# A two-block recommender on eight cores: end norms interleaved, attention product in token layout, a few steps moved

## Chip, cores and metric

One Trainium2 chip, all 8 cores; each core takes 256 of the 2048 sequences and runs the same program. The metric is the device time of the slowest core in microseconds (us), the median of several executions.

## What is computed

```python
seq = (item_emb[input_ids] + pos_emb[None]) * mask
for i in range(2):
    x = _layernorm(seq, ln1_g[i], ln1_b[i]); q = x
    scores = (q @ Wq[i] + bq[i]) @ (seq @ Wk[i] + bk[i]).T / 8
    scores = NEG where the key's row sums to 0, or the key comes later
    attn = softmax(scores) * sign(abs(sum(q)))          # the query flag
    x = attn @ (seq @ Wv[i] + bv[i]) + q
    x = _layernorm(x, ln2_g[i], ln2_b[i])
    x = relu(x @ W1[i] + b1[i]) @ W2[i] + b2[i] + x
    seq = x * mask
return _layernorm(seq, lnf_g, lnf_b)[:, -1, :] @ out_item_emb.T
```

64 tokens a sequence, 64 features, float32; the result is 2048 x 25000. Only the last token of the second block is needed.

## The kernel before

A core works in four passes of 64 sequences. A pass has four lanes of 16 sequences (eight tiles of 128 tokens, tile [128, 512]); lanes 0, 1 are group 0 and lanes 2, 3 group 1. GpSimd (POOL) gathers the 128 tiles of embedding rows one by one and adds the positions (L1079 to L1089), ahead of everything else.

The work is a list of 13 hand-ordered **halves** (`all_halves`, L1040; counted here from H0 to H12). A half interleaves up to four jobs, and TensorE (PE), ScalarE (ACT) and VectorE (DVE) each run their own list for it in program order, waiting on semaphores:

- `first`: block 1 of one group, from its tokens to its softmax weights.
- `second`: the rest of block 1 for the group that was `first` a half earlier: weights times values, residual, norm, the two dense layers.
- `rows` (even halves from H4) and `done` (odd halves from H5): block 2 for the last tokens of a pass, up to the norm called **end norm b** and the step z (L447).
- `end` (H6, H8, H10, H12): mask, the final norm called **end norm c**, the step **fin** (PE turns the hidden vectors, L451; ACT scales them, L460), and **hid** (DVE copies them to where the scoring product reads them, L491).

H4 is first (group 1, pass 1) with second (group 0, pass 1); H5 to H8 go on so through passes 2 and 3, H9 has only second and done, H10 to H12 finish block 2. A pass's scores are 13 **items**: PE multiplies (`multiply`, L496), ACT (DVE in the last 13) empties the PSUM pair (`leave`, L517), SP stores two 250 KB pieces. `spread("bcdegi", 0)` names the points of a half at which one item each stands, in PE's list and in ACT's. Up to item 18 all items use one pair of PSUM banks, so an item waits for the emptying of the item before it. The last 13 items run alone after H12 (the tail).

A norm is `bn_stats` and a chain of 13 small DVE steps (`CHAIN`, L31), most of which wait for the step before. `end_norm` (L462) runs its chain by itself: end c after `first_norm`'s own chain (L915), end b after `scale` (L993).

Weights times values, in `second`: PE turns the weights (L543), ACT copies them to block-diagonal tiles BLK with four instructions of 64 partitions (L709), PE multiplies (L575) with the features on the partitions, DVE adds the residual (L860), PE turns the sum back to tokens (L601), DVE takes its statistics (L853). In PE's list L601 stands behind points b and c and the turn of the normalized tokens of `first` (the **hat turn**, L583). The query flags `qrow` are moved by four DVE copies of 64x8 in the norm chain (L890). PE's fin stands ahead of L575 (L569).

Of the kernel before, what the change touches and what calls it, by code (L numbers as in the profile page):

```python
# [33 lines left out]
def recommender(nc, ids, item_emb, pos_emb, wqT, wkT, wv, w1, w2, cols, rows, out_emb, const, out):  # L34
# [28 lines left out]
    with ctx:  # L63
# [51 lines left out]
        BLK = [sb(f"BLK{v}", [P, TILES, P]) for v in range(WIDE)]  # L115
        VG = sb("VG", [P, LANES, PAIRS, P])
        RES = [VG[:, u].rearrange("p x f -> p (x f)") for u in LN]
# [3 lines left out]
        def S2N(u, n):  # L121
# [78 lines left out]
        dve_steps = (each("cen1", "hat1") + [("qs",), ("qsr",), ("qtok",)] + [("qrow", k) for k in range(4)]  # L200
                     + [(name, v) for v in range(WIDE) for name in ("max", "shift")]
                     + [(name, v) for v in range(WIDE) for name in ("den", "rden", "rq", "prob")]
                     + each("res1", "bn2") + each("cen2", "hat2", "seq2") + [("last", 0), ("last", 1)])
        act_steps = (each("keyT", "qT") + [("kflagT",)] + each("g")
                     + each("v", "exp") + [(h, v) for v in range(WIDE) for h in ("pA", "pB")] + each("yT", "hT", "s2N"))
        pe_steps = each("keyT", "hatT") + [("kflagT",)] + each("g", "v") + [("qs",)] + each("s", "pT", "pv", "xtok", "yT", "h", "o", "s2N")
# [38 lines left out]
        zeros = [bd["m"], bd["w1"], bd["w2"], bdv, bdg, bd["w1b"], bd["w2b"], last_i, G2B, bv3, BLK[0], BLK[1], P2T,  # L245
# [216 lines left out]
        def end_norm(dve, c, k, rows_in):  # L462
            nc.vector.bn_stats(ebn[:], rows_in).then_inc(dve_end, 1)
            dve.wait_ge(dve_end, DE.at(c, "bn" + k))
            for name in CHAIN:
                norm_step(dve, name, {q: es[q][:] for q in es}, lambda i: ebn[:, i:i + 1],
                          dve_end, lambda step: DE.at(c, step + "_" + k))
# [8 lines left out]
        def end_dve(dve, c, step):  # L476
            if step == "b":
                dve.wait_ge(dve_row, DR.at(c, "x2"))
                end_norm(dve, c, "b", X2[:, c, :])
            elif step == "z":  # L480
# [3 lines left out]
            elif step == "c":  # L484
                dve.wait_ge(pe_end, PE.at(c, "z"))
                nc.vector.tensor_scalar(zmE, pr[:, 0:D], last_all[:, c:c + 1], None, ALU.mult).then_inc(dve_end, 1)
                dve.wait_ge(dve_end, DE.at(c, "zm"))
                end_norm(dve, c, "c", zmE)
# [42 lines left out]
        def half_pe(pe, first=None, second=None, rows=None, done=None, end=None, slices={}, table=((), ())):  # L531
# [167 lines left out]
        def half_act(act, first=None, second=None, rows=None, done=None, end=None, slices={}, table=((), ())):  # L699
            def point(name):  # L700
                return slices.get(name, ())
            if second is not None:
                g2, n2 = second
                lanes2 = [(v, g2 * WIDE + v) for v in range(WIDE)]
                for v, u in lanes2:
                    act.wait_ge(pe_g[g2], PL[g2].at(n2, "pT", v))
                    for s in range(2):
                        h = slice(64 * s, 64 * s + 64)
                        nc.scalar.activation(BLK[v][h, :, h], pl[u][h, :].rearrange("p (k i) -> p k i", i=S),  # L709
                                             ACT.Copy).then_inc(act_g[g2], 1)  # L710
# [8 lines left out]
            if end is not None:  # L719
                end_act(act, end, "fin")  # L720
# [449 lines left out]
```

## Time and profile before

| | us |
|---|---|
| median of 3 runs | 442.89 (442.1 to 447.25) |
| the profiled execution, slowest core | 442.45 |
| its span on that core (core 2), first to last instruction | 440.7 |
| spans of the eight cores | 436.4 to 440.7 |
| busy: PE, DVE, POOL, ACT | 298.9, 272.3, 232.3, 174.3 |

All times below are us from the start of core 2's span. A line of the timeline gives start, length, engine, source line, operation, output and inputs, the count, and in brackets the idle time of the engine before it and what ended it. An instruction on PE counts twice where a float32 product is made in two passes.

### The profile page before, as it was taken

To read this page: it belongs to the slowest core of one execution; us is meant where nothing else is said; L and a number is where in the kernel's file an instruction comes from. 1 tells how busy PE (TensorE), PEld (TensorE's weight loads), DVE (VectorE), ACT (ScalarE), POOL (GpSimd) and SP (SyncE) were. 2 spreads that over 40 slices of the span, in tenths; PEclk is the share of its full clock that TensorE was granted. 3 is DMA by queue.
4 is the path that set the end of the run, shared out by engine and by line. 5 is a ranking of instruction groups with operands and counts; after the bars stand their busy time and mean duration, and the time that the engine had idled before them with its cause. 6 is when DMAs were issued, how large, how long until landed. Compare 5 with 4: busy or idle time off the path is not lost.

```text
span 440.7 us, 7111 instructions; the slowest of 8 cores (436.4 to 440.7 us)
## 1 busy us (share of the span) xinstructions
PE 298.9 (68%) x2402; PEld 189.1 (43%) x2402; DVE 272.3 (62%) x1101; ACT 174.3 (40%) x318; POOL 232.3 (53%) x414
## 2 busy tenths in 40 slices
PE   0024394797697697796659879873997947687750
PEld 0013373674574573683436445632572622132210
DVE  7350525777778777969964788679457372624440
ACT  1003144335445434443406455444436633445340
POOL 5888888888888888888887885000000000000000
PEclk9998687689899899988859999987799977889695
DMA  5135102101100000000005235411241451377587
GB/s 146 20 103 198 51 10 95 53 18 41 51 8 14 4 5 7 4 7 5 5 4 145 62 88 131 107 47 23 70 116 50 112 170 46 77 236 210 166 268 234
DMA packets 17498, 35.33 MB, mean 80 GB/s; under 512 B 7247, under 2 KB 9601, under 8 KB 17334
## 3 DMA queue, kind: packets, MB, share of 16 engines
q1 hardware_dynamic: 11296, 26.32, 21.3%
q10 hardware_dynamic: 2070, 7.52, 5.2%
q0 software_dynamic: 4096, 1.04, 1.6%
q8 instruction: 19, 0.31, 0.3%
q14 instruction: 17, 0.14, 0.1%
HBM read 12.42 MB, written 25.60 MB: 86 GB/s over the span
## 4 chain that ended last, share of the span: by engine, by line
PE 34%; POOL 27%; DVE 21%; issue 7%; ACT 5%; DMA 2%; SPq 1%; POOLq 0%; DVEq 0%
POOL s_tokens L1079 17%; PE po L513 7%; POOL s_tokens L1087 5%; POOL s_tokens L1089 5%; PE pl L434 3%; ACT s_outs L527 3%; PE pl L513 3%; PE pl L575 2%; PE pl L614 2%; PE pl L605 2%; PE pm L622 2%; PE pl L682 2%; PE pr L564 2%; DVE s_bn L833 2%; PE pl L687 1%
## 5 line engine op out<-in xcount | busy, mean ns | idle before, releaser
L1079 POOL DMA_INDIRECT s_tokens<-in_item_emb,s_idx_all x128 | 137.4, 1073 | 24.7 <-issue 5.4
L527 ACT ACTIVATE s_outs<-po 128x500 f32<-128x500 f32 (+1 forms) x57 | 31.6, 608 | 52.8 <-PE po L513 51.5
L1087 POOL TENSOR_TENSOR s_tokens<-s_tokens,s_pos 128x64 f32<-128x64 f32 x128 | 47.3, 369 | 3.5
L1089 POOL TENSOR_TENSOR s_tokens<-s_tokens,s_kept_all 128x64 f32<-128x64 f32 x128 | 42.4, 332 | 10.0
L434 PE MATMUL pl<-s_ident,s_work 128*128 128x128 f32 x192 | 31.1, 306 | 17.4 <-DVE s_work L849 7.6
L513 PE MATMUL po<-s_embT,s_hid 64*64 64x500 f32 (+1 forms) x248 | 35.7, 639 | 1.2 <-DVE s_hid L491 0.8
L434 PEld LDWEIGHTS pl<-s_ident,s_work 128*128 128x128 f32 x192 | 23.4, 155 | 28.7 <-issue 14.5
L833 DVE BATCH_NORM_STATS2 s_bn<-s_tokens 128x6 f32<-128x64 f32 x128 | 17.3, 208 | 29.5 <-POOL s_tokens L1089 29.4
L853 DVE BATCH_NORM_STATS2 s_bn<-pl 128x6 f32<-128x64 f32 x128 | 19.1, 214 | 12.6 <-PE pl L434 12.6
L301 PE MATMUL po<-s_ident,s_outs 128*128 128x128 f32 (+1 forms) x100 | 20.1, 364 | 10.0 <-DMA s_outs<-in_out_emb 8.3
L310 ACT ACTIVATE s_embT<-po 128x512 f32<-128x512 f32 (+1 forms) x25 | 14.4, 587 | 27.9 <-PE po L301 16.7
L434 PE MATMUL pl<-s_ident,s_tokens 128*128 128x128 f32 x64 | 11.8, 330 | 20.0 <-POOL s_tokens L1089 20.0
L527 ACT ACTIVATE s_outs<-pl 128x500 f32<-128x500 f32 (+1 forms) x34 | 18.7, 596 | 16.1 <-PE pl L513 13.9
L513 PE MATMUL pl<-s_embT,s_hid 64*64 64x500 f32 (+1 forms) x168 | 24.0, 665 | 0.8 <-DVE s_hid L491 0.8
L682 PE MATMUL pl<-s_work,s_bd_w 128*128 128x512 f32 x32 | 18.3, 699 | 6.0 <-ACT s_work L765 5.8
L750 ACT ACTIVATE s_work<-pl,s_col 128x512 f32<-128x512 f32 x16 | 11.7, 774 | 25.1 <-PE pl L434 25.0
L301 PEld LDWEIGHTS po<-s_ident,s_outs 128*128 128x128 f32 (+1 forms) x100 | 16.2, 191 | 12.1 <-issue 11.5
L709 ACT ACTIVATE s_BLK<-pl 64x512 f32<-64x512 f32 x32 | 18.9, 591 | 6.3 <-issue 3.4
L575 PE MATMUL pl<-s_BLK,s_VG 128*64 128x128 f32 x256 | 21.3, 336 | 0.0
L575 PEld LDWEIGHTS pl<-s_BLK,s_VG 128*64 128x64 f32 x256 | 19.1, 175 | 2.0 <-issue 2.0
L725 ACT ACTIVATE s_work<-pl,s_col 128x512 f32<-128x512 f32 x16 | 11.9, 779 | 19.7 <-PE pl L434 19.7
L634 PE MATMUL pl<-s_work 64*64 64x64 f32 x512 | 19.6, 230 | 0.0
(231 smaller groups left out, 626.2 us busy)
## 6 DMA issues: line engine op xcount, KB each, us to landing
out_scores<-s_outs SPq DMA_DIRECT2D x96, 250.0 KB, 3.6
s_outs<-in_out_emb ACTq DMA_DIRECT2D x12, 512.0 KB
s_tokens<-in_item_emb,s_idx_all POOLq DMA_INDIRECT x128
s_S<-in_const ACTq DMA_DIRECT2D x1, 1025.0 KB, 7.6
out_scores<-s_outs SPq DMA_DIRECT2D x8, 125.0 KB
s_work<-in_ids SPq DMA_DIRECT2D x16, 4.0 KB
s_last_i<-in_ids SPq DMA_DIRECT2D x8, 0.1 KB
s_outs<-in_out_emb ACTq DMA_DIRECT2D x1, 106.0 KB
```

Source lines behind the costliest of these rows:

```text
L301: m = nc.tensor.transpose(po[r % 2][:, a * P:a * P + n], raw[load % RAWS][0:n, at:at + 2, :].rearrange("p a f -> p (a f)"), ident[0:n, 0:n])
L434: m = nc.tensor.transpose(bank[:, x * P:(x + 1) * P], flat(tile, x * P, (x + 1) * P), ident[:])
L513: m = nc.tensor.matmul(banks[b + odd][half * BATCH:half * BATCH + BATCH, 0:w], hid[h, c * BATCH:(c + 1) * BATCH], embT[h, at // 2 + half * ...
L527: m = nc.scalar.activation(to, banks[b + odd][:, 0:w], ACT.Copy)
L575: m = nc.tensor.matmul(pl[u][64 * ab:64 * ab + 64, x * P:(x + 1) * P], VG[:, u, x, D * ab:D * ab + D], BLK[v][:, t, :], start=True, stop=T ...
L634: m = nc.tensor.matmul(pl[u][h, k * S:(k + 1) * S], G[v][h, k * S:(k + 1) * S], KT[u][h, k * S:(k + 1) * S], start=False, stop=(k == TILES ...
L682: nc.tensor.matmul(pl[u][:], bd["w2"][:], KT[u][:], start=True, stop=True).then_inc(pe_g[g2], 1)
L833: m = nc.vector.bn_stats(bn[:, u, 1, t, :], SEQ(n, u)[:, t, :])
L853: m = nc.vector.bn_stats(bn[:, u, 0, t, :], pl[u][:, t * D:(t + 1) * D])
L1079: nc.gpsimd.indirect_dma_start(out=tokens[:, q, t, :], out_offset=None, in_=item_emb, in_offset=bass.IndirectOffsetOnAxis(ap=idx_all[:, i: ...
L1087: nc.gpsimd.tensor_tensor(here, here, pos[:].unsqueeze(1).broadcast_to([P, PER, D]), ALU.add).then_inc(pos_added, 1)
L1089: nc.gpsimd.tensor_tensor(here, here, bc(kept_all[:, j * PER:(j + 1) * PER]), ALU.mult).then_inc(seq_made, 1)
```

## The change

Five edits. (1) The chains of end norms c and b alternate step by step with the chains of `first_norm` and of `second`; the mask and statistics of c now come before the token statistics. (2) PE's and ACT's fin move behind the hat turn. (3) Weights times values is made with the tokens on the partitions: ACT copies the turned weights with one instruction a lane into PT; for each lane PE adds the residual into the same PSUM bank by four products of QT with the identity, then 16 products of 64x64; BLK, L860 and L601 are gone, and the statistics read that bank directly. (4) The four flag copies go to ACT, behind point f. (5) In halves with `end` the items stand at d, e, f, g, i, j instead of b, c, d, e, g, i (in H10 at c instead of b). Two clearings of BLK on POOL are gone too.

```diff
-        def end_norm(dve, c, k, rows_in):
+        def end_bn(dve, c, k, rows_in):
+            dve.wait_ge(*((dve_row, DR.at(c, "x2")) if k == "b" else (dve_end, DE.at(c, "zm"))))
             nc.vector.bn_stats(ebn[:], rows_in).then_inc(dve_end, 1)
...
+        def end_chain(dve, c, k, name):
...
+            norm_step(dve, name, {q: es[q][:] for q in es}, lambda i: ebn[:, i:i + 1],
+                      dve_end, lambda step: DE.at(c, step + "_" + k))
+        def end_hat(dve, c, k, rows_in):
...
@@ half_pe @@
-            if end is not None:
-                end_pe(pe, end, "fin")
             if second is not None:
                 for v, u in lanes2:
-                    pe.wait_ge(act_g[g2], AL[g2].at(n2, "pB", v))
+                    pe.wait_ge(act_g[g2], AL[g2].at(n2, "pT", v))
+                    for x in range(PAIRS):
+                        nc.tensor.matmul(pl[u][:, x * P:(x + 1) * P], QT[u][:, x * P:(x + 1) * P], ident[:],
+                                         start=(x == 0), stop=False, skip_group_check=True)
                     for t in range(TILES):
-                        ab, x = t % 2, t // 2
-                        m = nc.tensor.matmul(pl[u][64 * ab:64 * ab + 64, x * P:(x + 1) * P], VG[:, u, x, D * ab:D * ab + D], BLK[v][:, t, :],
-                                             start=True, stop=True, skip_group_check=True)
+                        for s in range(2):
+                            h = slice(64 * s, 64 * s + 64)
+                            m = nc.tensor.matmul(pl[u][h, t * D:(t + 1) * D], PT[v][h, t * S:(t + 1) * S],
+                                                 VG[h, u].rearrange("p x f -> p (x f)")[:, t * D:(t + 1) * D],
+                                                 start=False, stop=(t == TILES - 1), skip_group_check=True)
                     m.then_inc(pe_g[g2], 1)
             multiply(pe, point("b"))
...
                 nc.tensor.transpose(pr[0:D, 0:P], A2[:], ident[:]).then_inc(pe_row, 1)
+            if end is not None:
+                end_pe(pe, end, "fin")
             multiply(pe, point("c"))
-            if second is not None:
-                for v, u in lanes2:
-                    pe.wait_ge(dve_g[g2], DL[g2].at(n2, "res1", v))
-                    turn(pl[u], RES[u]).then_inc(pe_g[g2], 1)
@@ half_act @@
-                    for s in range(2):
-                        h = slice(64 * s, 64 * s + 64)
-                        nc.scalar.activation(BLK[v][h, :, h], pl[u][h, :].rearrange("p (k i) -> p k i", i=S),
-                                             ACT.Copy).then_inc(act_g[g2], 1)
+                    nc.scalar.activation(PT[v][:], pl[u][:], ACT.Copy).then_inc(act_g[g2], 1)
...
             leave(nc.scalar, point("f"))
+            if first is not None:
+                act.wait_ge(dve_g[g], DL[g].at(n, "qtok"))
+                mine = slice(g * WIDE, (g + 1) * WIDE)
+                for s in range(2):
+                    for ab in range(2):
+                        nc.scalar.activation(st["qrow"][64 * ab:64 * ab + 64, mine, s::2], st["qtok"][64 * s:64 * s + 64, mine, ab::2],
+                                             ACT.Copy).then_inc(act_g[g], 1)
@@ half_dve @@
             def first_norm():
+                if end is not None:
+                    end_dve(dve, end, "c")
                 token_stats(*lanes[0])
+                if end is not None:
+                    end_bn(dve, end, "c", zmE)
                 token_stats(*lanes[1])
                 dve.wait_ge(dve_b[g], n * WIDE + WIDE)
                 for name in CHAIN:
                     norm_step(dve, name, {q: sz[q][:, mine, 1, :] for q in sz}, lambda i: bn[:, mine, 1, :, i],
                               dve_z[g], lambda step: DZ[g].at(n, step))
+                    if end is not None:
+                        end_chain(dve, end, "c", name)
+                if end is not None:
+                    end_hat(dve, end, "c", zmE)
...
+            if second is not None:
+                row_chain(3)
+                row_chain(4)
             if end is not None:
                 end_dve(dve, end, "hid")
             if second is not None:
-                residual(*lanes2[0])
-                row_chain(3)
-                residual(*lanes2[1])
-                row_chain(4)
                 attention_stats(*lanes2[0], chain=5)
...
+            if done is not None:
+                end_bn(dve, done, "b", X2[:, done, :])
             if second is not None:
                 dve.wait_ge(dve_g[g2], DL[g2].at(n2, "bn2", WIDE - 1))
             for name in CHAIN:
...
+                if done is not None:
+                    end_chain(dve, done, "b", name)
...
             if done is not None:
-                end_dve(dve, done, "b")
+                end_hat(dve, done, "b", X2[:, done, :])
@@ all_halves @@
-                half(engine, first=(1, n + 1), second=(0, n + 1), rows=n, end=n - 1, slices=spread("bcdegi", 0))
+                half(engine, first=(1, n + 1), second=(0, n + 1), rows=n, end=n - 1, slices=spread("defgij", 0))
```

H8 and H10 change their points in the same way. Where `first` is missing (H10, H12), end norm c stays a chain by itself, and end norm b in H11 too.

## Rows read from the trace of the kernel before

**Rows 1.** Windows of H5 to H8: length, busy PE, PEld, DVE, ACT, POOL, clock, DMA.
```profile
177.00:214.50 37.50, 28.81 (x248) 21.48 (x246) 31.80 (x127) 14.26 (x26) 32.73 (x57) 0.91 0.03 5
214.50:260.60 46.10, 34.88 (x277) 21.57 (x277) 32.20 (x138) 19.67 (x37) 39.34 (x68) 0.85 0.24 61
260.60:298.20 37.60, 32.99 (x301) 20.63 (x299) 29.00 (x125) 20.26 (x37) 9.43 (x19) 0.95 0.38 97
298.20:342.00 43.80, 33.03 (x280) 19.88 (x277) 29.50 (x134) 20.21 (x39) 0.00 (x0) 0.88 0.26 66
```

**Rows 2.** Timeline: DVE's last wait for tokens; POOL finishing tiles 96 and 128.
```profile
145.12 1.11 DVE L833 BATCH_NORM_STATS2 s_bn<-s_tokens 128x6 f32<-128x64 f32 x8 [3.27 <-POOL s_tokens L1089]
...
209.80 0.29 POOL L1089 TENSOR_TENSOR s_tokens<-s_tokens,s_kept_all 128x64 f32<-128x64 f32 x1
...
270.88 0.29 POOL L1089 TENSOR_TENSOR s_tokens<-s_tokens,s_kept_all 128x64 f32<-128x64 f32 x1
```

**Rows 3.** Timeline of PE, front of H6.
```profile
225.39 0.48 PE L451 MATMUL pr<-s_ident,s_tokens 128*128 128x128 f32 x1 [7.03 <-DVE s_tokens L474]
225.80 3.68 PE L575 MATMUL pl<-s_BLK,s_VG 128*64 128x128 f32 x32
...
231.28 1.22 PE L434 MATMUL pl<-s_ident,s_work 128*128 128x128 f32 x8
...
234.61 1.88 PE L605 MATMUL pl<-s_work,s_bd_m 128*128 128x512 f32 x4
```

**Rows 4.** Window in the front of H6, PE alone: length, busy, granted clock, DMA.
```profile
225.40:231.30 5.90, 5.90 (x42) 0.50 0.03 4
```

**Rows 5.** Timeline of DVE, H6 and H8: z, end chain c, statistics, G2B; two chain steps.
```profile
213.89 0.34 DVE L482 SCALAR_TENSOR_TENSOR s_tokens<-pr,s_col,s_tokens 64x128 f32<-64x128 f32 x1 [0.52 <-PE pr L445]
...
222.26 0.20 DVE L781 TENSOR_TENSOR s_es_sum<-s_ebn 128x1 f32<-128x1 f32 x1
...
224.80 0.15 DVE L469 TENSOR_SCALAR s_es_sum<-s_es_sum 128x1 f32<-128x1 f32 x1
...
234.37 0.36 DVE L853 BATCH_NORM_STATS2 s_bn<-pl 128x6 f32<-128x64 f32 x2 [4.09 <-PE pl L434]
...
247.09 0.28 DVE L986 SCALAR_TENSOR_TENSOR s_G2B<-pm,s_cbias,s_abrow 128x64 f32<-128x64 f32 x1 [1.65 <-PE pm L654]
...
296.98 0.34 DVE L482 SCALAR_TENSOR_TENSOR s_tokens<-pr,s_col,s_tokens 64x128 f32<-64x128 f32 x1 [1.16 <-PE pr L445]
...
323.86 0.17 DVE L800 TENSOR_TENSOR s_sz_tmp<-s_sz_tmp,s_sz_m 128x16 f32<-128x16 f32 x1
...
324.20 0.17 DVE L803 SCALAR_TENSOR_TENSOR s_sz_rho<-s_sz_tmp,s_sz_rho 128x16 f32<-128x16 f32 x1
...
328.45 0.28 DVE L986 SCALAR_TENSOR_TENSOR s_G2B<-pm,s_cbias,s_abrow 128x64 f32<-128x64 f32 x1 [1.20 <-PE pm L654]
```

**Rows 6.** Timeline of PE: L575 and hat turn of H5, an item, a lane's scores.
```profile
182.72 1.97 PE L575 MATMUL pl<-s_BLK,s_VG 128*64 128x128 f32 x32
186.77 1.69 PE L434 MATMUL pl<-s_ident,s_work 128*128 128x128 f32 x8 [2.08 <-DVE s_work L849]
...
270.17 1.07 PE L513 MATMUL po<-s_embT,s_hid 64*64 64x500 f32 x8
...
326.85 1.15 PE L634 MATMUL pl<-s_work 64*64 64x64 f32 x32
```

**Rows 7.** Groups by line and form: busy, mean ns of one, idle before.
```profile
L614 PE MATMUL pl<-s_bdv,s_work 128*128 128x128 f32 x128 | 16.9, 275 | 0.0
L622 PE MATMUL pm<-s_bdg,s_work 128*128 128x2 f32 x128 | 14.8, 246 | 0.0
L725 ACT ACTIVATE s_work<-pl,s_col 128x512 f32<-128x512 f32 x16 | 11.9, 779 | 19.7 <-PE pl L434 19.7
L860 DVE TENSOR_TENSOR s_VG<-pl,s_work 128x512 f32<-128x512 f32 x16 | 10.6, 683 | 4.8 <-PE pl L575 4.8
L890 DVE COPY s_st_qrow<-s_st_qtok 64x8 f32<-64x8 f32 x32 | 6.2, 192 | 0.8
```

More of the change, by code:

```diff
@@ L114, in recommender @@
         QT = [slot(i) for i in (6, 7, 12, 13)]
-        BLK = [sb(f"BLK{v}", [P, TILES, P]) for v in range(WIDE)]
+        PT = [sb(f"PT{v}", [P, 512]) for v in range(WIDE)]
         VG = sb("VG", [P, LANES, PAIRS, P])
-        RES = [VG[:, u].rearrange("p x f -> p (x f)") for u in LN]
         S2 = sb("S2", [P, 2 * LANES, 512])
@@ L199, in recommender @@
         pe_row = sem("pe_row")
-        dve_steps = (each("cen1", "hat1") + [("qs",), ("qsr",), ("qtok",)] + [("qrow", k) for k in range(4)]
+        dve_steps = (each("cen1", "hat1") + [("qs",), ("qsr",), ("qtok",)]
                      + [(name, v) for v in range(WIDE) for name in ("max", "shift")]
                      + [(name, v) for v in range(WIDE) for name in ("den", "rden", "rq", "prob")]
-                     + each("res1", "bn2") + each("cen2", "hat2", "seq2") + [("last", 0), ("last", 1)])
+                     + each("bn2") + each("cen2", "hat2", "seq2") + [("last", 0), ("last", 1)])
         act_steps = (each("keyT", "qT") + [("kflagT",)] + each("g")
-                     + each("v", "exp") + [(h, v) for v in range(WIDE) for h in ("pA", "pB")] + each("yT", "hT", "s2N"))
-        pe_steps = each("keyT", "hatT") + [("kflagT",)] + each("g", "v") + [("qs",)] + each("s", "pT", "pv", "xtok", "yT", "h", "o", "s2N")
+                     + each("v") + [("qrow", k) for k in range(4)] + each("exp") + each("pT", "yT", "hT", "s2N"))
+        pe_steps = each("keyT", "hatT") + [("kflagT",)] + each("g", "v") + [("qs",)] + each("s", "pT", "xtok", "yT", "h", "o", "s2N")
         DZ = [Steps(dve_z[g], norm_steps("") + [("kflag",)]) for g in GR]
@@ L244, in bc @@
             return ap.unsqueeze(2).broadcast_to([ap.shape[0], ap.shape[1], w])
-        zeros = [bd["m"], bd["w1"], bd["w2"], bdv, bdg, bd["w1b"], bd["w2b"], last_i, G2B, bv3, BLK[0], BLK[1], P2T,
+        zeros = [bd["m"], bd["w1"], bd["w2"], bdv, bdg, bd["w1b"], bd["w2b"], last_i, G2B, bv3, P2T,
                  kflag[0], kflag[1], LT, X2]
@@ L476, in end_dve @@
         def end_dve(dve, c, step):
[L477 to L480, printed above, removed]
+            if step == "z":
                 dve.wait_ge(pe_end, PE.at(c, "o"))
@@ L718, in half_act @@
             leave(nc.scalar, point("a"))
-            if end is not None:
-                end_act(act, end, "fin")
             leave(nc.scalar, point("b"))
@@ L730, in half_act @@
                 nc.scalar.activation(rT[:], pr[0:D, 0:P], ACT.Copy).then_inc(act_row, 1)
+            if end is not None:
+                end_act(act, end, "fin")
             leave(nc.scalar, point("c"))
@@ L841, in first_norm @@
                               dve_z[g], lambda step: DZ[g].at(n, step))
+                    if end is not None:
+                        end_chain(dve, end, "c", name)
+                if end is not None:
+                    end_hat(dve, end, "c", zmE)
                 for v, u in lanes:
@@ L885, in query_mask @@
                     nc.vector.tensor_scalar(st["qtok"][:, mine, :], st["qsr"][:, mine, :], gsum[:, 1:2], 0.0, ALU.add, ALU.not_equal).then_inc(dve_g[g], 1)
-                elif step in ("e1", "e2"):
-                    s = 0 if step == "e1" else 1
-                    dve.wait_ge(dve_g[g], DL[g].at(n, "qtok"))
-                    for ab in range(2):
-                        nc.vector.tensor_copy(st["qrow"][64 * ab:64 * ab + 64, mine, s::2],
-                                              st["qtok"][64 * s:64 * s + 64, mine, ab::2]).then_inc(dve_g[g], 1)
             def softmax_weights(v, u):
@@ L914, in half_dve @@
                 first_norm()
-            if end is not None:
+            elif end is not None:
                 end_dve(dve, end, "c")
+                end_bn(dve, end, "c", zmE)
+                for name in CHAIN:
+                    end_chain(dve, end, "c", name)
+                end_hat(dve, end, "c", zmE)
             if done is not None:
@@ L1047, in all_halves @@
                 half(engine, first=(0, n + 1), second=(1, n), done=n - 1)
-                half(engine, first=(1, n + 1), second=(0, n + 1), rows=n, end=n - 1, slices=spread("bcdegi", 0))
+                half(engine, first=(1, n + 1), second=(0, n + 1), rows=n, end=n - 1, slices=spread("defgij", 0))
             half(engine, first=(0, LAST), second=(1, LAST - 1), done=LAST - 2, slices=spread("abcdehj", 6))
-            half(engine, first=(1, LAST), second=(0, LAST), rows=LAST - 1, end=LAST - 2, slices=spread("bcdegi", ITEMS))
+            half(engine, first=(1, LAST), second=(0, LAST), rows=LAST - 1, end=LAST - 2, slices=spread("defgij", ITEMS))
             half(engine, second=(1, LAST), done=LAST - 1, slices=spread("abcdehj", ITEMS + 6))
-            half(engine, rows=LAST, end=LAST - 1, slices=spread("bdfghi", 2 * ITEMS))
+            half(engine, rows=LAST, end=LAST - 1, slices=spread("cdfghi", 2 * ITEMS))
             half(engine, done=LAST, slices=spread("abcdefj", 2 * ITEMS + 6))
```

12 lines of the change are left out of this document (3 added, 9 removed).

## The prediction

> **What bounds the kernel now.** I read first which wait for tokens is the last, then a table of windows cut at the halves, then the timelines of PE and DVE in the front of the longest half.
>
> DVE waits for gathered tokens for the last time at 145.12 [rows 2]. Whatever is saved before that, in H0 to H3 or in the setup, POOL's gathers take back, so I count it as zero. Later POOL runs ahead of the others: its 96th tile, the last that H6 needs, is there at 210.1, and DVE takes those statistics at about 215; the 128th is there at 271.2, and H8 starts at 298.
>
> From H5 to H8 the halves last 37.5, 46.1, 37.6 and 43.8 us [rows 1]. In H5 DVE is busy for 31.8 of 37.5, in H7 PE for 33.0 of 37.6: these two are dense. H6 and H8, those with `end`, are 6 to 9 us longer with hardly more work. The front of H6 shows why [rows 3]: PE is idle for 7.03 us ahead of fin, until DVE has done the end norm c, whose chain ran alone from 222.26 to 224.80 after the whole first norm [rows 5]. Behind fin PE runs at half its clock (granted 0.50, the level of 1.2 GHz, for 5.9 us [rows 4]): weights times values takes 3.68 where it took 1.97 in H5 [rows 3, 6]. And DVE then stands 4.09 us at its statistics (234.37), waiting for the turn L601 that PE does only behind two items and the hat turn [rows 5].
>
> **The change, part by part.**
>
> *Fin later and chains alternated (H6, H8).* Count from the step z, 213.89 in H6, to DVE's G2B, 247.09, from where DVE works almost without a gap into the next half: 33.2 us [rows 5]. The new order, from z = 0:
>
> - DVE: mask at 0.7 to 1.0 (PE must turn z back first, a gap of some 0.4 that DVE spent on statistics before); 16 token statistics and one of c, 2.3: 3.3; in H6 the 96th tile holds up the second lane by 0.4: 3.7. Then 26 alternated steps. Alone, 13 steps of c take 2.54 [rows 5], 0.195 each, because each waits for the one before. Where the chain already has foreign steps in between, two chain steps 0.34 apart hold two others, so 0.115 a step [rows 5]: 26 × 0.115 = 3.0: 6.7. Mean and hat of c 0.5, centre, flags and the first lane's hat 2.1: 9.3.
> - PE turns weights and tokens (until 4) and starts weights times values at once, since fin is no longer in front. Its new price: per lane 4 products of QT with the identity, 128 columns each: L605 needs 1.88 for eight times 128 columns [rows 3], some 0.15 of it the end of the last, so 0.22 each, 0.89 (L614, the same shape, has 0.26 as a mean over both clocks [rows 7]); and 16 products of 64x64 as the scores of a lane, 1.15 with the end of the last, 1.08 without [rows 6]: 1.97 a lane, 3.94 in all, against 1.97 for L575 [rows 6] and some 1.0 for L601 (eight turns, 1.22 as the hat turn [rows 3] with its end). At 2.4 GHz it ends at 8, with part of it at 1.2 GHz at 10. Either way the hat turn starts near 9.8 and ends at 10.9; fin 11.2.
> - ACT: two QT copies of 0.78 [rows 7], the flags, fin: 12.4. DVE's hid stands in front of its statistics and waits for just this: statistics from 12.7 (before: 20.5).
> - PE meanwhile: g 1.72, ends 13.0; item d 1.0, 14.0; values 2.2; query sums 1.7, 18.0; scores 1.6, item e, scores 1.6, item f, g2 0.9: 23.9. DVE has reached its wait for the sums at 17.1, so PE leads. G2B at 24.0.
>
> 33.2 - 24.0 = **9.2 in H6**. H8, where no tile is waited for, goes from 296.98 to 328.45, 31.5 [rows 5]; by the same steps DVE is the last at the hat turn (8.5) and G2B falls at 22.6: **8.9**. With no overlap at all of the two chains each loses 2.5 of it. Items b and c of these halves become f and j: f is in the sum, j is not hidden (below).
>
> *Back of H6 and H8.* From G2B on the order on DVE is as before, apart from point j: 0.
>
> *Weights times values in the other halves.* It removes two residuals of 0.68 on DVE, a turn on PE with its wait, two of four ACT copies (ACT has room: 14 to 20 us busy a half [rows 1]), and adds 1.0 to PE. H4: the hat turn comes 1.5 later, but g no longer waits for residual and turn: -0.7. H5, bounded by DVE: -1.4 residual; -0.8 the four flag copies of 0.19 [rows 7]; -2.4 for chain b, put between steps that wait anyway, +0.9 for what it lengthens them; and PE's gap of 2.08 with the half-clock hat turn (1.69 [rows 6]) closes, so that DVE's waits at and ahead of the query sums shrink by 1.9: together **-5.6**, which POOL's tile 96 just allows (z of H6 at 207.6, tile at 210.1). H7, bounded by PE in front: +1.0 for item j at its start, +1.0 for the longer product ahead of the hat turn and as much again because the shorter handshake behind it gains PE nothing there, less the 0.9 by which g no longer waits for L601: +2.1; then -2.4 for chain b in its back: **-0.3**. H9 has j, the longer product and the alternated chain too: about -0.4.
>
> *Flag copies on ACT.* ACT has nothing in hand between f and the turn of hat2, and the flags are wanted only at the weights, some 10 us later. Bounds: 0 hidden; 4 × 0.19 = 0.8 a half if not. I take 0.
>
> *H10 to H12, tail, setup.* No chain to alternate with, the same order; the tail starts at the hid of H12 and moves with it. The clearings of BLK lie under the setup. 0.
>
> A rule of the skill speaks against the new product. First the row: a lane's scores, 16 products of 64x64 whose two row halves write one PSUM bank, as the new ones do, take 1.15 [rows 6]; g's two products of 512 columns take 1.88, 1.72 without the end of the last [rows 3], 1.68 ns a column, so 16 × 64 columns one after another would be 1.72. The Trainium skill, "TensorEngine Tiling (Array Packing)", Gotcha 1: PSUM Pressure, says that different row tiles cannot access the same PSUM bank simultaneously, and its Key Properties say that a change of tiling mode drains the engine. By that rule the pairs would not overlap; the row says they do in part, and I keep 1.08.
>
> **Sum.** H4 -0.7, H5 -5.6, H6 -9.2, H7 -0.3, H8 -8.9, H9 -0.4: -25.1. From the profiled execution's own 442.45 (span 440.7 and 1.75 around it) that gives 417.35; the median of the runs lies 0.44 above that execution, so I predict 417.5.
>
> **Rivals.**
>
> - *The new product is dearer.* If its 16 small products a lane run one after another (1.72), it costs 5.2 a half in place of 3.94: +1.3 in five halves, +6: 423. If each of the 40 products a half pays a full weight load (L622 with 2 columns: 14.8 / 128 = 0.116 a record, 0.23 a product [rows 7]), 9.2 a half, +5.3, in five halves +26 at most: 443, the bound of this unknown. Against both: the scores of a lane [rows 6]. The Trainium skill's rule above speaks for the first.
> - *The wait only changes its place.* PE no longer waits for fin, but DVE's hid now stands behind PE's hat turn and ACT's QT copies, ahead of all statistics; and hat1 comes 2 later than before. If PE stays at 1.2 GHz there, the front of H6 and H8 gains half of what I count, 9 less, and H5's gain shrinks to its DVE work, 3 less: 430. For it: half the clock after each gap [rows 4]. Against it: there is no long gap left ahead of it.
> - *All of it hides.* PE, without holes, keeps 2.4 GHz in H6 to H9, and j falls into gaps: another 8: 409.
> - *Slower.* One mechanism: PE becomes the bound of all five halves H5 to H9 because the 40 products a half load their weights one by one at 1.2 GHz: 40 × 0.46 = 18.5 in place of 3.94, +14.6 in five halves, +73 less 25: 490. Faster than before ends where the product takes over 3.94 + 25.1/5 = 9.0 a half. Against it: the same shapes in L614 and L634 already run at under a third of that price [rows 6, 7].
>
> **How the numbers follow.** My forecast (412 to 426) 0.66; dearer product (420 to 443) 0.13; the wait that moves (426 to 440) 0.12; all hidden (406 to 412) 0.06; slower 0.03. 2% is 8.9 us, about what a measurement of this kernel tells from no change: below 434 is faster. From the cases: faster 0.66 + 0.11 + 0.09 + 0.06 = 0.92, less a little for halves I have not followed row by row: 0.91; within 2% 0.06; slower 0.03. The range from 408 to 431 leaves out the dearest product, the slow case and the ends of two others.
>
> **What would show it.** Right: no wait of PE for end norm c over 3 us; the front of H6 and H8 from z to G2B near 24 and 23; weights times values near 3.9 and no DVE wait of 4 us ahead of L853; the H5 window some 32 long, H7 about as before. Wrong: the new product above 5; a DVE wait at hid of over 3 us; PE's clock at 0.50 through the front of H6 and H8; DVE waiting for POOL in H6 by more than 1 us.

## The result, and the profile after

The changed kernel takes 427.28 us (median of 4 runs, 425.2 to 427.98) where the kernel before took 445.07 beside it (442.1 to 449.47): the ratio is 0.961, 95% interval 0.953 to 0.970. It is faster, by 17.8 us; I had forecast 25.1. The profiled execution took 427.24 us, its span on the slowest core 425.2.

The slowest core alone can mislead, because the cores differ by up to 7.7 us within one execution. So I cut the profiled execution of each kernel at the same DVE instructions on all eight cores and took the mean (z is the step of `end`, G2B the one that ends the front of a half with rows; the fourth column of numbers is the sum's term). In the stretch up to G2B of H4 kernels that are alike there differ by up to 1.4 between executions (166.0 to 167.4), so its -1.7 is no sure measure of H4:

| stretch | before | after | change | forecast |
|---|---|---|---|---|
| start to G2B of H4 | 167.7 | 166.0 | -1.7 | -0.7 |
| back of H4 | 11.6 | 12.0 | +0.4 | 0 |
| H5, to z of H6 | 34.7 | 30.4 | -4.3 | -5.6 |
| z to G2B, H6 | 32.0 | 25.2 | -6.8 | -9.2 |
| back of H6 and H7, to z of H8 | 49.9 | 52.1 | +2.2 | -0.3 |
| z to G2B, H8 | 31.0 | 22.7 | -8.3 | -8.9 |
| back of H8 and H9, to z of H10 | 44.8 | 46.5 | +1.7 | -0.4 |
| H10 and H11, to z of H12 | 31.2 | 31.8 | +0.6 | 0 |

Windows of the halves H5 to H8 in the profile after; the columns are those of [rows 1]:

```profile
179.50:211.50 32.00, 27.05 (x283) 19.99 (x283) 27.59 (x118) 13.32 (x27) 28.04 (x47) 1.00 0.03 5
211.50:250.60 39.10, 33.14 (x305) 20.92 (x307) 29.61 (x134) 18.13 (x37) 33.11 (x58) 0.91 0.24 59
250.60:290.80 40.20, 36.60 (x346) 23.13 (x347) 26.11 (x115) 20.39 (x41) 17.80 (x35) 0.92 0.41 104
290.80:325.70 34.90, 30.32 (x308) 19.07 (x307) 26.52 (x132) 18.56 (x39) 0.00 (x0) 1.00 0.27 68
```

H5 is 32.0 where it was 37.5, H6 39.1 where it was 46.1, H8 34.9 where it was 43.8 [rows 1]. H7 is longer, 40.2 for 37.6, with PE busy for 36.6 of it: PE is the bound there, more than before. These windows, and the lines below, are of the slowest core of this execution, core 6. Now DVE through H6 to H8 in the profile after (timeline):

```profile
210.89 0.34 DVE L481 SCALAR_TENSOR_TENSOR s_tokens<-pr,s_col,s_tokens 64x128 f32<-64x128 f32 x1 [0.68 <-PE pr L444]
...
214.18 0.26 DVE L783 TENSOR_TENSOR s_es_sum<-s_ebn 128x1 f32<-128x1 f32 x1
...
217.53 0.15 DVE L471 TENSOR_SCALAR s_es_sum<-s_es_sum 128x1 f32<-128x1 f32 x1
...
223.37 0.23 DVE L488 COPY s_hid<-s_tokens 128x64 f32<-128x64 f32 x1 [1.02 <-ACT s_tokens L459]
...
223.52 0.35 DVE L863 BATCH_NORM_STATS2 s_bn<-pl 128x6 f32<-128x64 f32 x2
...
237.07 0.28 DVE L995 SCALAR_TENSOR_TENSOR s_G2B<-pm,s_cbias,s_abrow 128x64 f32<-128x64 f32 x1 [4.12 <-PE pm L652]
...
268.54 0.22 DVE L955 TENSOR_TENSOR s_rhat<-pr,s_row 128x64 f32<-128x64 f32 x1 [4.42 <-PE pr L606]
...
273.54 0.23 DVE L884 SCALAR_TENSOR_TENSOR s_st_qs<-s_sz_sum,s_gsum,pm 128x16 f32<-128x16 f32 x1 [2.45 <-PE pm L620]
...
289.60 0.34 DVE L481 SCALAR_TENSOR_TENSOR s_tokens<-pr,s_col,s_tokens 64x128 f32<-64x128 f32 x1 [0.70 <-PE pr L444]
...
312.11 0.28 DVE L995 SCALAR_TENSOR_TENSOR s_G2B<-pm,s_cbias,s_abrow 128x64 f32<-128x64 f32 x1 [2.88 <-PE pm L652]
```

The two chains interlock: c's first step (L783, 214.18) to its mean (217.53) took 3.35 for 26 steps, where I took 3.0. DVE waits 1.02 at hid, and then starts its statistics at once: the 4.09 us wait of [rows 5] is gone. But DVE now waits 4.12 at G2B in H6 and, in H7, 4.42 at X2a (L955) and 2.45 at the query sums, each time for PE. PE in the fronts of H6, H7 and H8 (timeline):

```profile
213.64 1.16 PE L569 MATMUL pl<-s_ident,s_work 128*128 128x128 f32 x8
...
214.72 1.15 PE L574 MATMUL pl<-s_VG,s_PT 64*64 64x64 f32 x32
...
220.19 1.82 PE L433 MATMUL pl<-s_ident,s_work 128*128 128x128 f32 x8 [2.15 <-DVE s_work L859]
...
222.01 0.42 PE L450 MATMUL pr<-s_ident,s_tokens 128*128 128x128 f32 x1
...
222.22 2.64 PE L603 MATMUL pl<-s_work,s_bd_m 128*128 128x512 f32 x4
...
250.61 1.56 PE L510 MATMUL po<-s_embT,s_hid 64*64 64x500 f32 x8
...
252.10 1.97 PE L433 MATMUL pl<-s_ident,s_work 128*128 128x128 f32 x8
...
258.52 1.16 PE L569 MATMUL pl<-s_ident,s_work 128*128 128x128 f32 x8
...
259.61 1.15 PE L574 MATMUL pl<-s_VG,s_PT 64*64 64x64 f32 x32
...
274.99 1.88 PE L510 MATMUL po<-s_embT,s_hid 64*64 64x500 f32 x6
...
298.01 1.23 PE L433 MATMUL pl<-s_ident,s_work 128*128 128x128 f32 x8 [0.67 <-DVE s_work L859]
...
299.50 1.98 PE L603 MATMUL pl<-s_work,s_bd_m 128*128 128x512 f32 x4
```

PE's 7.03 us wait for fin [rows 3] is gone; fin (L450) starts straight behind the hat turn. A lane of the new product is 1.09 for the four identity products (to the start of L574) and 1.08 for the sixteen small ones: 4.34 a half, against the 3.94 that I took; the small ones are exactly the scores' price. In H6 the hat turn waits 2.15 for DVE's hat and then takes 1.82, g 2.64; in H8, with a wait of 0.67 at the same place, they take 1.23 and 1.98. The clock in these stretches (windows, PE alone: length, busy, granted clock, DMA):

```profile
220.20:224.80 4.60, 4.60 (x15) 0.63 0.03 6
252.00:254.00 2.00, 2.00 (x13) 0.50 0.34 113
275.00:278.00 3.00, 2.52 (x20) 0.50 0.02 5
290.80:312.00 21.20, 20.19 (x255) 1.00 0.19 45
```

0.50 is the level of 1.2 GHz, 1.00 that of 2.4. H8's front runs at 2.4 throughout, the pieces of H6 and H7 that I had priced at 2.4 do not.

The cores of this one execution run the same program and differ in just this. PE in H6 on core 5, then at the start of H7 on core 0 (timelines):

```profile
216.62 1.35 PE L433 MATMUL pl<-s_ident,s_work 128*128 128x128 f32 x8 [0.73 <-DVE s_work L859]
...
218.11 1.98 PE L603 MATMUL pl<-s_work,s_bd_m 128*128 128x512 f32 x4
```

```profile
247.12 1.07 PE L510 MATMUL po<-s_embT,s_hid 64*64 64x500 f32 x8
248.12 1.09 PE L433 MATMUL pl<-s_ident,s_work 128*128 128x128 f32 x8
```

On cores 4, 5 and 7 the low stretch of H6 comes earlier, in PE's first turns behind z; the product ends later, the wait ahead of the hat turn is only 0.64 to 0.80, the turn and g run at 2.4 GHz, and the front takes 23.6. On cores 0, 1, 2 and 6 the wait is 1.97 to 2.29, the turn is slow, and the front takes 24.7 to 26.3. On core 3 DVE waits 1.37 for POOL's last tile of H6; its turn is at full clock behind a wait of 1.84, the clock falls later, and the front takes 27.6.

### The profile page after: what moved, and what is told of

The parts are those of the page before. It is cut to its first block, busy times and chain, and to the rows that moved or that the text cites. A ratio compares the mean times of both kernels' runs of the same rounds, so it can differ in the third digit from the quotient of the medians.

```text
span 425.2 us, 7713 instructions; the slowest of 8 cores (417.5 to 425.2 us)
## 1 busy us (share of the span) xinstructions
PE 304.2 (72%) x2702; PEld 195.7 (46%) x2722; DVE 249.8 (59%) x1053; ACT 169.0 (40%) x334; POOL 230.0 (54%) x412
## 4 chain that ended last, share of the span: by engine, by line
PE 40%; POOL 28%; DVE 15%; issue 6%; ACT 5%; DMA 2%; SPq 1%; POOLq 0%; DVEq 0%
POOL s_tokens L1088 17%; PE po L510 7%; POOL s_tokens L1096 6%; POOL s_tokens L1098 5%; PE pl L433 4%; ACT s_outs L524 3%; PE pl L510 3%; PE pr L561 2%; PE pl L603 2%; PE pl L632 2%; PE pl L612 2%; PE pl L569 2%; PE pl L574 2%; PE pm L620 2%; PE pl L680 1%
## 5 line engine op out<-in xcount | busy, mean ns | idle before, releaser
L433 PE MATMUL pl<-s_ident,s_work 128*128 128x128 f32 x192 | 31.8, 313 | 16.0 <-DVE s_work L859 6.4
L510 PE MATMUL po<-s_embT,s_hid 64*64 64x500 f32 (+1 forms) x248 | 37.1, 656 | 0.9 <-DVE s_hid L488 0.8
L718 ACT ACTIVATE s_work<-pl,s_col 128x512 f32<-128x512 f32 x16 | 11.8, 777 | 35.7 <-PE pl L433 35.6
L433 PE MATMUL pl<-s_ident,s_tokens 128*128 128x128 f32 x64 | 11.3, 319 | 20.2 <-POOL s_tokens L1098 20.2
L863 DVE BATCH_NORM_STATS2 s_bn<-pl 128x6 f32<-128x64 f32 x128 | 19.2, 213 | 5.1 <-PE pl L574 4.0
L300 PEld LDWEIGHTS po<-s_ident,s_outs 128*128 128x128 f32 (+1 forms) x100 | 15.9, 189 | 11.4 <-issue 11.0
L603 PE MATMUL pl<-s_work,s_bd_m 128*128 128x512 f32 x32 | 18.3, 701 | 0.9 <-ACT s_work L718 0.9
L569 PE MATMUL pl<-s_ident,s_work 128*128 128x128 f32 x128 | 18.8, 292 | 0.0
L632 PEld LDWEIGHTS pl<-s_work 64*64 64x64 f32 x512 | 17.8, 146 | 1.9 <-issue 0.5
L433 PEld LDWEIGHTS pl<-s_ident,s_tokens 128*128 128x128 f32 x64 | 8.8, 166 | 21.4 <-POOL s_tokens L1098 14.8
```

The lines of the kernel that those rows point to most:

```text
L300: m = nc.tensor.transpose(po[r % 2][:, a * P:a * P + n], raw[load % RAWS][0:n, at:at + 2, :].rearrange("p a f -> p (a f)"), ident[0:n, 0:n])
L433: m = nc.tensor.transpose(bank[:, x * P:(x + 1) * P], flat(tile, x * P, (x + 1) * P), ident[:])
L510: m = nc.tensor.matmul(banks[b + odd][half * BATCH:half * BATCH + BATCH, 0:w], hid[h, c * BATCH:(c + 1) * BATCH], embT[h, at // 2 + half * ...
L569: nc.tensor.matmul(pl[u][:, x * P:(x + 1) * P], QT[u][:, x * P:(x + 1) * P], ident[:], start=(x == 0), stop=False, skip_group_check=True)
L603: nc.tensor.matmul(pl[u][:], bd["m"][:], QT[u][:], start=True, stop=True).then_inc(pe_g[g], 1)
L632: m = nc.tensor.matmul(pl[u][h, k * S:(k + 1) * S], G[v][h, k * S:(k + 1) * S], KT[u][h, k * S:(k + 1) * S], start=False, stop=(k == TILES ...
```

## The experiments

Each kernel is timed against the kernel before on the same chip, whose medians were 445.07, 445.48, 446.48 and 446.14 in the four sets. A difference between kernels of different sets therefore carries about 1 us of doubt. Stretches are means over the cores of the profiled execution, as above.

**The product and the flags alone.** The end steps go back to the old order: fin, hid, both chains in loops of their own, the old points.

```diff
                 m.then_inc(pe_row, 1)
+            if end is not None:
+                end_pe(pe, end, "fin")
             if second is not None:
...
-            if end is not None:
-                end_pe(pe, end, "fin")
             multiply(pe, point("c"))
...
-                    if end is not None:
-                        end_chain(dve, end, "c", name)
...
-                if done is not None:
-                    end_chain(dve, done, "b", name)
...
-                half(engine, first=(1, n + 1), second=(0, n + 1), rows=n, end=n - 1, slices=spread("defgij", 0))
+                half(engine, first=(1, n + 1), second=(0, n + 1), rows=n, end=n - 1, slices=spread("bcdegi", 0))
```

> The new product and the flag turns alone: fin ahead of the product again, both end norms' chains in one piece after the others, items at the old points. If the order of the end steps carries the gain, as I forecast, the fronts of H6 and H8 (z to G2B) go back from 26.2 and 22.5 us to some 34 and 31, chain b costs its 2.4 again in H5, H7 and H9, and j gives back some 2 in H7 and H9: 427.3 + 7 + 9 + 6 - 4 = about 445, no faster than the kernel before. If the product carries a good part of it (the residual, the turn and the handshake that it removes), it is 434 to 438.

446.49, ratio 1.004 (1.0005 to 1.008): no gain at all, as the first case had it. The front of H6 is 34.6, of H8 32.8, longer than before the change. PE at the front of H6 in this run (timeline):

```profile
222.29 0.47 PE L450 MATMUL pr<-s_ident,s_tokens 128*128 128x128 f32 x1 [8.39 <-DVE s_tokens L476]
...
222.56 1.91 PE L571 MATMUL pl<-s_ident,s_work 128*128 128x128 f32 x8
...
224.40 1.97 PE L576 MATMUL pl<-s_VG,s_PT 64*64 64x64 f32 x32
...
226.30 2.07 PE L571 MATMUL pl<-s_ident,s_work 128*128 128x128 f32 x8
```

PE waits 8.39 for fin, and behind that wait the longer product runs at half the clock: 1.84 for the identity products of a lane and 1.90 for the small ones (differences of the starts) in place of 1.09 and 1.08. With the old order the new product is a loss just where it should have helped. (This run undoes fin's place and the items' points together; which of the two carries how much, no run tells apart.)

**The old product.**

```diff
-                            m = nc.tensor.matmul(pl[u][h, t * D:(t + 1) * D], PT[v][h, t * S:(t + 1) * S],
...
+                        m = nc.tensor.matmul(pl[u][64 * ab:64 * ab + 64, x * P:(x + 1) * P], VG[:, u, x, D * ab:D * ab + D], BLK[v][:, t, :],
...
+                    turn(pl[u], RES[u]).then_inc(pe_g[g2], 1)
...
+                residual(*lanes2[0])
                 row_chain(3)
+                residual(*lanes2[1])
```

> Only the product goes back: diagonal blocks, residual on DVE, turn on PE; the later fin, the alternated chains, the flag turns and the new points stay. If the longer product (4.34 us a half where 1.97 stood) is what ate the forecast gain, PE's fronts of H7 and H9 get shorter by 1 to 2 each, H5 pays the residual's 1.4 and more, and H6 and H8 pay the handshake: 427 to 430. If the product is a gain by itself in each of the halves, as I forecast (H5 -3, H4 -0.7, H6 and H8 some -1 each), it is 432 to 436. Below 425: the product is a loss.

430.65, ratio 0.968 (0.964 to 0.971): 3.4 slower than the whole change, just above the first case. By stretch the new product is worth 2.2 up to G2B of H4 (in doubt by 1.4, as said), 1.7 in the front of H6 and 1.9 in that of H8 (where with the old product all eight cores have a low stretch, with the new one core), 0.6 in H5 (I had expected 1.4 and more), nothing in H9 (I had expected a loss of 1 to 2), and costs 3.3 in H7 (48.8 with the old product, 52.1 with the new). H7 in this run (timelines of PE, then DVE):

```profile
264.36 1.97 PE L571 MATMUL pl<-s_BLK,s_VG 128*64 128x128 f32 x32
...
269.71 1.09 PE L434 MATMUL pl<-s_ident,s_VG 128*128 128x128 f32 x8
...
272.93 0.23 DVE L963 TENSOR_TENSOR s_rhat<-pr,s_row 128x64 f32<-128x64 f32 x1 [0.32 <-PE pr L606]
```

The old product and its turn take PE 1.97 and 1.09, and X2a, which waits 4.42 us for PE in the changed kernel, waits 0.32. The 3.3 are not all PE's work. Cores with no low clock at the start of H7 need 19.2 for its front (tokens' statistics to query sums) with the old product and 20.7 with the new (one core): 1.5. The rest is the clock: with the new product seven cores start H7 in a low stretch and six have a second one behind the sums; with the old product four and none.

**The flags on DVE again.**

```diff
-                        nc.scalar.activation(st["qrow"][64 * ab:64 * ab + 64, mine, s::2], st["qtok"][64 * s:64 * s + 64, mine, ab::2],
...
+                elif step in ("e1", "e2"):
...
+                        nc.vector.tensor_copy(st["qrow"][64 * ab:64 * ab + 64, mine, s::2],
```

> Only the flag turns go back to DVE. If ACT hides them (my zero): DVE has 0.8 us more in each of H5 to H8, of which the dense H5 shows most and H6 to H8, where DVE waits for PE around them, little: 427 to 429. If on ACT they delay yT and the exponentials behind them (0.89 us in a row ahead of the copy of hat2's turn), it is 424 to 426.

427.30 against 427.28: nothing. The back of H5, from the query sums to z, is 14.6 instead of 13.7, so the 0.8 is there, on DVE, where DVE is the bound. Why it does not reach the end is not shown. In this execution no core has a low clock in the front of H5, where two cores of the changed kernel have one, and that front is 0.85 shorter.

**The chains in one piece, fin late.**

```diff
-                    if end is not None:
-                        end_chain(dve, end, "c", name)
...
-                if done is not None:
-                    end_chain(dve, done, "b", name)
...
+                end_bn(dve, done, "b", X2[:, done, :])
+                for name in CHAIN:
+                    end_chain(dve, done, "b", name)
                 end_hat(dve, done, "b", X2[:, done, :])
```

> Everything of the change but the alternation: end norm c's chain stands in one piece behind the first norm, end norm b's in one piece behind the scaling, as before; fin stays late, the product and the points stay new. If the alternation is worth what I forecast for it, the fronts of H6 and H8 lose 2.5 each less what PE covers, H5, H7 and H9 lose 1.5 to 2.4 each: 434 to 438. If PE sets these fronts now and covers the chains, only H8 and H5 show something: 429 to 431, and the later fin by itself carries nearly all of the gain.

436.22 (435.01 to 437.8), ratio 0.979 (0.971 to 0.987): the alternation is worth 8.9 us, as the first case had it; the sum of the stretches gives 8.6. The fronts lose 2.5 (H6) and 2.8 (H8), the back of H5 2.5, H9 2.0; H7 loses only 0.2, where 1.5 to 2.4 was expected. Chain c in this run (DVE, timeline), as it stands alone:

```profile
222.00 0.16 DVE L783 TENSOR_TENSOR s_es_sum<-s_ebn 128x1 f32<-128x1 f32 x1
...
224.74 0.15 DVE L471 TENSOR_SCALAR s_es_sum<-s_es_sum 128x1 f32<-128x1 f32 x1
```

It takes 2.74, with nothing between its steps. The three runs stack: product and flags 446.5, with the later fin and the new points 436.2 (-10.3), with the alternation 427.3 (-8.9).

**The identity products twice.** The second time starts from a cleared bank.

```diff
+                    for twice in range(2):
                         for x in range(PAIRS):
                             nc.tensor.matmul(pl[u][:, x * P:(x + 1) * P], QT[u][:, x * P:(x + 1) * P], ident[:],
                                              start=(x == 0), stop=False, skip_group_check=True)
```

> The identity products of weights times values are issued twice, the second time from a cleared bank: 8 more products of 128 columns a half, 8 x 0.27 = 2.2 us of PE at the full clock. If PE sets the front of every half now (which would make the product's 4.34 us a half the term that ate the gain of H5 and H7), each of H5 to H9 gets longer by about 2.2: some 438. If DVE sets H5 and H8 and PE only H6, H7 and H9, about 434. If there is slack ahead of the products, below 430.

434.95 (431.83 to 437.73), ratio 0.980 (0.969 to 0.991), but not for the reason given for 434. By stretch: H5 +1.2, H6 -0.3, H7 +0.3, H8 +1.9, H9 +0.9, and 1.6 ahead of G2B of H4; the rest of the 7.7 is not located, as the profiled execution is the fastest of the four. H6 and H7, where PE sets the front, pay next to nothing. PE in H6 (timeline), and the clock in H7 (windows, PE alone):

```profile
212.88 2.05 PE L570 MATMUL pl<-s_ident,s_work 128*128 128x128 f32 x16
214.86 1.15 PE L575 MATMUL pl<-s_VG,s_PT 64*64 64x64 f32 x32
...
219.44 1.35 PE L433 MATMUL pl<-s_ident,s_work 128*128 128x128 f32 x8 [0.37 <-DVE s_work L860]
...
220.94 1.98 PE L604 MATMUL pl<-s_work,s_bd_m 128*128 128x512 f32 x4
```

```profile
272.00:274.00 2.00, 2.00 (x45) 1.00 0.17 64
274.00:276.00 2.00, 2.00 (x41) 1.00 0.00 0
276.00:278.00 2.00, 1.68 (x14) 1.00 0.61 130
```

In H6 the 1.8 us more PE work (0.90 a lane, by the starts) fills the 2.15 us wait at the hat turn. It waits 0.37, keeps the full clock, and takes 1.35, g 1.98. In H7 PE's front is 1.8 longer on this core (tokens' statistics to query sums 24.08, in the changed kernel 22.3), but the stretch at 1.2 GHz behind it (274.9 to 278 in the changed kernel) is absent, and from the sums to z it takes 14.5 instead of 16.1.

H8 again differs by core. This window is the same piece of its front, about 19 to 23 behind z, on core 6 and on core 3:

```profile
305.80:309.20 3.40, 3.40 (x26) 0.50 0.02 5
...
307.70:311.10 3.40, 3.40 (x64) 1.00 0.02 5
```

Three cores without such a low stretch need 23.6 in H8's front, 1.1 more than the 22.5 of the changed kernel: what the 1.8 of work leaves behind PE's wait of 0.67, in which DVE was ahead, as I had put it. Five cores with one need 25.1.

**Item j of H6 and H8 ahead of P2's turn.**

```diff
+            last_two = "ii" if half is half_pe else "ij"
...
-                half(engine, first=(1, n + 1), second=(0, n + 1), rows=n, end=n - 1, slices=spread("defgij", 0))
+                half(engine, first=(1, n + 1), second=(0, n + 1), rows=n, end=n - 1, slices=spread("defg" + last_two, 0))
```

> In H6 and H8 PE takes the sixth item at point i, in its idle 1.9 us ahead of the turn of P2, instead of at j; ScalarE still evicts it at j. If j stands on the path of the fronts of H7 and H9 (1.56 us for it, and the turn behind it at the low clock, 1.97 instead of 1.09), each gets shorter by 1.5 to 2.5: 422.5 to 424.5, with the front of H7 (tokens' statistics to query sums, 22.3 us) near 20. If these fronts are set by the other work of PE or by DVE, or the second item at i delays the turn of P2 by as much, it stays at 427.

422.66, ratio 0.949 (0.941 to 0.958): 4.6 faster than the change, as the first case had it. H7 is 50.0 for 52.1, H9 43.3 for 46.5, the front of H7 19.7 for 22.1 on the mean. PE at the end of H6 (timeline):

```profile
249.53 1.07 PE L510 MATMUL po<-s_embT,s_hid 64*64 64x500 f32 x8 [1.30 <-ACT s_outs L524]
...
250.53 0.66 PE L694 MATMUL pr<-s_ident,s_P 128*128 128x128 f32 x4
...
251.03 1.04 PE L433 MATMUL pl<-s_ident,s_work 128*128 128x128 f32 x8
```

The item stands in the idle time ahead of P2T's turn, and the next half's first turn, right behind, takes 1.04 at full clock (1.97 in the changed kernel, behind an item of 1.56). No core starts H7 or H9 in a low stretch now; in the changed kernel seven do in H7 and all eight in H9. The item itself is the smaller part: where the clock is not low, H7's front is 20.7 with it and 19.5 to 20.2 without.

**The fronts of H7 and H9 emptied**, then the same with the old product.

```diff
-            half(engine, first=(0, LAST), second=(1, LAST - 1), done=LAST - 2, slices=spread("abcdehj", 6))
+            half(engine, first=(0, LAST), second=(1, LAST - 1), done=LAST - 2, slices=spread("dehj", 6))
...
-            half(engine, second=(1, LAST), done=LAST - 1, slices=spread("abcdehj", ITEMS + 6))
+            half(engine, second=(1, LAST), done=LAST - 1, slices=spread("defghij", 16))
...
-            half(engine, end=LAST)
+            half(engine, end=LAST, slices=spread("aab", 36))
```

> The sixth item of H6 and H8 at PE's second place of point i, as in the run before; H7 keeps four items (d, e, h, j), H9's seven go to d to j, behind its front; three items move into H12, where PE is idle during end norm c. If PE's items are what holds the fronts of H7 and H9: H7 about 3 shorter than with the sixth item moved alone (50.0 from G2B to z on the mean), until DVE sets it at about 47; H9 (43.3) 2 to 3 shorter; H12 up to 1 longer; 416 to 419. If the moved items only make the backs and H12 longer, 421 to 424.

> The same points with the product of before (diagonal blocks, residual on DVE, turn on PE). With the items out of the way, PE has room in H7 and DVE sets it more: the new product then saves DVE's residual and the handshake in H7 too, and this kernel is 4 to 6 slower than the one with the new product. If the new product's longer PE time still sets H7 and H9, it is 0 to 2 slower, or faster.

418.83 (ratio 0.941) and 424.68 (0.955), both as their first cases had it. H7 falls to 46.9, H9 to 40.3; H12 pays 2.3 for its three items. With the fronts empty, the old product is no better in H7 (47.1): what the new one cost there it cost only as long as PE was full. A new bound comes up: with the new product three cores now wait 1.37 to 1.38 in H6 for POOL's last tile, where one did in the changed kernel.

**The items of H12 in H11; and H6 and H8 without e and f.** Against the kernel with emptied fronts, the first:

```diff
-            half(engine, done=LAST, slices=spread("abcdefj", 29))
-            half(engine, end=LAST, slices=spread("aab", 36))
+            half(engine, done=LAST, slices=spread("abcdefghij", 29))
+            half(engine, end=LAST, slices=spread("", 39))
```

and the second has "dgii" on PE and "dgij" on ScalarE in H6 and H8, ten items in H11 and "aabb" in H12.

> As the kernel with emptied fronts (418.8), but the three items of H12 stand in H11, at its points g, h and i between the steps of its end chain. H12 took 7.5 with them and 5.2 without. If in H11 they fit into PE's waits for yT, h and o (0.4 to 1.0 us each), H12 gives back 2.3 and H11 loses 1 to 2: 417 to 418.5. If each delays the step behind it by its whole 1.07, nothing is gained: 419 to 420.

> As the kernel with emptied fronts (418.8), and H6 and H8 lose items e and f, which stand between the scores and the product that G2B waits for; later halves take them (H11 has ten items, H12 four). If PE's items are what keeps DVE waiting at G2B (4.12 and 2.88 us in the profile of the changed kernel), the fronts of H6 and H8 get 1.5 to 2 shorter each, the ends 2 to 3 longer: 416 to 419. If other work of PE or the low clock sets G2B, the fronts stay at 24.9 and 22.3 and it is 420 to 422.

The first gives 416.85 (414.56 to 418.2), ratio 0.935 (0.928 to 0.941), the fastest of all: H12 gives back 2.5, H11 loses 2.7, so by its stretches it is level with the one before it, and the 2.0 between the medians is not settled. Its H7 (DVE, timeline, core 1):

```profile
253.01 2.11 DVE L835 BATCH_NORM_STATS2 s_bn<-s_tokens 128x6 f32<-128x64 f32 x16
...
264.78 0.22 DVE L955 TENSOR_TENSOR s_rhat<-pr,s_row 128x64 f32<-128x64 f32 x1 [1.74 <-PE pr L606]
...
270.10 0.23 DVE L884 SCALAR_TENSOR_TENSOR s_st_qs<-s_sz_sum,s_gsum,pm 128x16 f32<-128x16 f32 x1 [2.84 <-PE pm L620]
```

The front, statistics to query sums, is 17.1 (22.3 in the changed kernel), the wait at X2a 1.74. The second gives 422.39, just above its last case: the fronts of H6 and H8 are 1.3 and 0.7 shorter than with e and f on the mean, and H9 to H12 lose more. Here too the mean mixes two clocks. H6's G2B without e and f on a core that runs at 2.4 GHz from the hat turn to there (DVE, timeline, core 4):

```profile
229.19 0.28 DVE L995 SCALAR_TENSOR_TENSOR s_G2B<-pm,s_cbias,s_abrow 128x64 f32<-128x64 f32 x1 [1.15 <-PE pm L652]
```

With e and f the wait on such cores is 2.8 and the front 23.6, without them 1.15 and 21.6; in H8 the wait is 2.5 against 1.2, the front 22.1 against 20.8. So e and f are more than half of DVE's wait at G2B at full clock; what goes beyond 2.8 in the 4.12 of the slowest core goes with its low clock.

## Why the prediction was right in kind and short in size

**Right.** That PE's wait for fin and the lone chain hold H6 and H8: the later fin and its points bring 10.3, the alternation 8.9, and H8's front came out at 22.7 where I had 22.6, and H6's at 23.6 against 24.0 on the three cores whose turn and g run at 2.4 GHz. H5 gave 4.3 of 5.6: on six of the eight cores it is 29.4 to 29.8, some 5 shorter than before, on two it is 33.0, where the mean granted clock in its front is 0.84 and 0.86. Its back (query sums to z) fell from 17.1 to 13.7, of which the alternation is 2.5 and the flags 0.9. The flags on ACT cost nothing that the runs show. The Trainium skill's rule that I weighed ("TensorEngine Tiling (Array Packing)", Gotcha 1: PSUM Pressure) does not hold in this trace: row halves writing one bank overlap, 1.08 a lane and not 1.72; the records of the two halves of a pair start 7 ns apart, the pairs 58 ns.

**Wrong: the step "H7, bounded by PE in front", and H9 after it.** The mechanism was named, the size was not. Together the two stretches came to +3.9 against my -0.7: 4.6 of the 9 us that are missing. I priced item j at +1.0; moved into PE's idle time it gives 2.1 in H7 and 3.2 in H9. I priced the product at +1.0 twice, less 0.9; taking it away gives 3.3. The work alone was priced about right: by the cores without a low stretch j is worth 0.5 to 1.2 and the product 1.5. What the sum put at nothing is PE's clock in these places. On the slowest core item j takes 1.56 and the turn behind it 0.9 more than at full clock, and a second low stretch behind the sums costs H7's back 1.5 on six cores (16.1, against 14.5 on the two without). The run with emptied fronts shows that it is PE's items that hold both halves: H7 and H9 together give back 11.4 when nothing but items is moved.

**Wrong: the clock in H6's front.** I let the hat turn start at 9.8 behind z (on the slowest core it starts at 9.3) and took it at 2.4 GHz, 1.1, and g at 1.72. Behind the 2.15 us wait they take 1.82 and 2.64, 1.3 more than behind the short wait of H8 (1.23 and 1.98), and on the slowest core a second stretch (230.6 to 234.0, granted 0.50) is slow too: 6.8 for 9.2 on the mean. In the run with the doubled product the wait is 0.54 at most, and the turn is at full clock on all eight cores; in the changed kernel itself it is slow on the four cores that wait about 2 and on no other. So the slow turn goes with the wait and not with the work behind it. A wait of 2 does not always bring it: with the flags on DVE one core waits 2.29 and its turn takes 1.33. I had named PE's low clock in these fronts as a rival, the wait that moves its place; it came in part, in H6 on five cores behind the product and in H8 on one (24.1, where seven have 22.5).

The product's identity part is a term mis-sized, 1.09 a lane for 0.89, 0.4 a half. The four products are not it: issued twice they take 1.98, so four more cost 0.90, as I had them. The other 0.19 stands, by the starts of the records, at the two changes between 128x128 and 64x64 products, some 0.1 at each: I had named the change of mode and put it at nothing. Of the dearer products that I had as rivals (5.2 or 9.2 a half) neither came, nor the slower case that rests on them, and of the case in which all hides there is no sign. Of the signs of being wrong one came on one core, a wait of over 1 us for POOL in H6. The shortfall of 8.9 us, stretch by stretch: 1.3 in H5, 2.4 in H6, 2.5 in H7, 0.6 in H8, 2.1 in H9, 0.6 behind, less 0.6 up to the end of H4.

## What to carry to other kernels

Work that is moved off an engine's wait lands on the engine that comes next; here PE took it, so independent work (the items) belongs where PE waits for others, not where it leads. Work out for each place how long TensorE's wait ahead of it is, and where it is near 2 us price what follows at both clocks. Compare the cores of one execution before taking a mean: where their clocks differ, they tell work and clock apart. A part that is no gain in the old order (the product with the flags, +1.0) can be a gain in the new one (the product alone, -3.4, and -5.9 with the fronts emptied), so parts of a change should be undone from both ends.

## What the runs showed of the hardware

The hat turn ran at 2.4 GHz behind waits of 0.37 (H6 with the doubled product) and 0.67 us (H8) and mostly at 1.2 GHz behind one of 2.15 (H6). That 2 us of added products can be free, as they were in H6, I had not expected. Waits are not the whole rule. Ahead of item j PE waits 1.87 before the turn of P2 on core 0 and on core 6 alike; j then takes 1.07 on the one and 1.56 on the other. In H7 of the changed kernel the clock fell at 274.9 although PE had not idled longer than 0.2 us at a time since 250.02, and with the doubled product it fell in H8 at 305.8, on core 6, although PE had not idled longer than 0.21 since 292. Why it did there, why two cores of eight fell in H5, and why cores with the same waits differ, stays open.
